# The last four heads' output products formed in the first group's attention, with its bias rows, spread weights and a table load placed elsewhere

**Profile.** How to read it: one execution, slowest core, us unless ns; L and a number is a source line. 1 busy time by engine, 2 the same in 40 slices (tenths; PEclk the granted TensorE clock), 3 DMA queues, 4 the chain that set the end, 5 groups by cost and what they waited for, 6 DMA issues and landing times. The chain is left out here.

```text
span 1840.6 us, 29072 instructions
## 1 busy us (share of the span) xinstructions
PE 1782.9 (97%) x10656; PEld 1415.8 (77%) x10656; DVE 926.1 (50%) x1575; ACT 630.8 (34%) x1096; POOL 703.8 (38%) x526
## 2 busy tenths in 40 slices
PE   6899999999999999999899988999999999999997
PEld 4577777777778777777777777888888888888885
DVE  3666667576566767566323883242423242333322
ACT  4333333334333434333223113333333333333332
POOL 2231323132131323123000045575757575747564
PEclk9999999999999999999999998999999999999999
DMA  7000102020010102020222116042305220522011
GB/s 270 24 1 30 41 7 63 7 64 1 33 37 18 53 6 64 7 71 5 74 100 93 65 69 201 0 114 91 68 0 137 91 46 0 137 91 46 0 23 23
DMA packets 68796, 104.49 MB, mean 57 GB/s; under 512 B 12528, under 2 KB 29680, under 8 KB 68720
## 3 DMA queue, kind: packets, MB, share of 16 engines
q1 hardware_dynamic: 53568, 76.85, 12.5%
q0 software_dynamic: 7200, 16.78, 5.1%
q10 hardware_dynamic: 7952, 9.73, 1.4%
HBM read 78.18 MB, written 25.17 MB: 56 GB/s over the span
## 5 line engine op out<-in xcount | busy, mean ns | idle before, releaser
L1922 DVE CAST hh<-hid 128x512 fp32r<-128x512 f32 x128 | 95.9, 749 | 431.9 <-ACT hid L1850 431.9
L1767 POOL TENSOR_TENSOR w1l<-w_raw,w1h 128x512 fp32r<-128x512 f32 x112 | 184.5, 1647 | 146.3 <-ACT w1h L1842 146.1
L466 POOL TENSOR_TENSOR prob<-prob,rinv 128x512 f32<-128x512 f32 x64 | 66.8, 1043 | 409.3 <-DVE rinv L726 409.3
L97 PE MATMUL bank_o<-Mh,mix_h 128*128 128x512 f32 x512 | 205.6, 401 | 2.3 <-DVE mix_l L697 1.4
L97 PE MATMUL e_h<-xh,w1h 128*128 (+1 forms) x512 | 200.8, 392 | 4.1 <-POOLq L1810 3.8
L97 PE MATMUL e_y<-w2h,hh 128*128 128x512 f32 x512 | 200.7, 392 | 1.2 <-DVE hl L1924 0.7
L99 PE MATMUL bank_o<-Mh,mix_l 128*128 128x512 f32 x512 | 199.9, 390 | 0.0
L99 PE MATMUL e_h<-xh,w1l 128*128 (+1 forms) x512 | 199.8, 390 | 0.0
L98 PE MATMUL e_h<-xl,w1h 128*128 (+1 forms) x512 | 199.7, 390 | 0.0
L98 PE MATMUL bank_o<-Ml,mix_h 128*128 128x512 f32 x512 | 199.7, 390 | 0.0
L98 PE MATMUL e_y<-w2l,hh 128*128 128x512 f32 x512 | 199.3, 389 | 0.0
(11 more groups left out here) (312 smaller groups left out, 3469.5 us busy)
## 6 DMA issues: line engine op xcount, KB each, us to landing
w_raw<-in_W_dram SPq DMA_DIRECT2D x56, 512.0 KB, 4.1
stage<-in_x_dram SPq DMA_DIRECT2D x8, 1024.0 KB, 5.9
x_res<-in_x_dram SPq DMA_DIRECT2D x32, 256.0 KB, 2.7
out_dram<-x_res SPq DMA_DIRECT2D x32, 256.0 KB, 2.0
flat_dram<-flat_sb ACTq DMA_DIRECT2D x32, 256.0 KB, 2.0
rows<-out_dram SPq DMA_DIRECT2D x4, 1024.0 KB, 5.3
stage<-in_W_dram SPq DMA_DIRECT2D x8, 512.0 KB, 5.4
x_res<-out_dram SPq DMA_DIRECT2D x3, 1024.0 KB, 5.0
```

What stands on the lines that cost most here:

```text
L97: nc.tensor.matmul(out, ah, bh, start=start and n == 0, stop=False)
L466: nc.gpsimd.tensor_tensor(prob[:, i % 2, :, :], prob[:, i % 2, :, :], rinv[:, :].unsqueeze(2).to_broadcast([P, HB, C]), ALU.mult).then_inc ...
L1767: nc.gpsimd.tensor_tensor(w1l[:, k, :, :], w1_at(pair, chunk), w1h[:, k, :, :].bitcast(F32), ALU.subtract).then_inc(S["w1_lo"], 1)
L1922: nc.vector.tensor_copy(hh[:, k, :], hid[:, k, :]).then_inc(S["h_hi"], 1)
```

**Old kernel.**

| | us |
|---|---|
| median of 3 runs | 1843.73 (1843.26 to 1846.33) |
| the profiled execution | 1842.45 |
| its span | 1840.6 |
| TensorE matmuls busy in the span | 1782.9 (97%) |
| VectorE busy | 926.1 (50%) |
| ScalarE busy | 630.8 (34%) |
| GpSimd busy | 703.8 (38%) |

**Computes.**

```
x = x + attn(cond(x, itok_B_0_7, weights, fside))
x = x + ffn(cond2(x, W, A, Bm, scalings, itok_B_0_6))
# cond:  out = einsum('bct,bcd->bdt', x, weights[subjects]) + bias[subjects][:, :, None]
# attn:  h = x @ WA + bA;  kv_lat, q_lat = split(h)
#        k_rope = rope(h @ WB + bB);  q_rope = rope(h @ WC + bC)
#        q = q_lat @ WUQ;  k = kv_lat @ WUK;  v = kv_lat @ WUV   (16 heads of 128)
#        scores over [q, q_rope] and [k, k_rope], causal, softmax
#        return heads @ WZ + bZ
```

**Patch.** Four things are done. The matmuls, high parts and low parts of `M` for heads 12 to 15 leave the last round of `absorb_weights`; they are done in the first front, two heads after the condition products and two after the latents, from tiles that outlive the first block (`upv_late`, `wz_late`). The first group's bias rows go from ahead of the condition products to behind the third of them, into `bank_o`. VectorE's share of the spreading follows the second round and not the third. The `attend` table (704 KB) and `bZ` (256 KB, one row to all partitions) are loaded by SyncE after the first x tile and not by ScalarE at the start; SyncE waits for them at the end of the block.

```
--- before.py
+++ after.py
@@ -124,13 +124,17 @@
             return ctx.enter_context(nc.semaphore(name))
 
         up = {n: sb(f"up_{n}", [P, NH * DH]) for n in "qkv"}
-        wz_own = sb("wz_raw", [P, 2, NPAIR, T])
-        wz = (K["stage"], K["x_res"], wz_own[:, 0, :, :], wz_own[:, 1, :, :])
+        wz_own = sb("wz_raw", [P, NPAIR, T])
+        wz = (K["stage"], K["x_res"], wz_own, K["wz_late"])
         wa = sb("wa_raw", [P, TC, 2 * L])
         wc = sb("wc_raw", [P, 2, DR * NH])
+        upT_q, upT_v = sb("upT_q", [P, 2, 512]), sb("upT_v", [P, 512])
+        sb("late", [P, 5 * 512])
+        upT_k = sb("upT_k", [P, 2, 512])
         wb = sb("wb_raw", [P, 2, DR])
         fside = sb("fside_raw", [2 * LOW, C])
-        upT = {n: sb(f"upT_{n}", [P, 2, 512]) for n in "qkv"}
+        upT = dict(q=(upT_q[:, 0, :], upT_q[:, 1, :]), k=(upT_k[:, 0, :], upT_k[:, 1, :]),
+                   v=(upT_v[:, :], K["upv_late"][:, :]))
         bank_t = {n: bank(f"w_t{n}") for n in "qkv"}
         bank_a = bank("w_a")
         bank_m = [bank(f"w_m{i}") for i in range(4)]
@@ -143,7 +147,7 @@
         t_mm = {n: sem(f"w_t{n}_mm") for n in "qkv"}
         t_ev = {n: sem(f"w_t{n}_ev") for n in "qkv"}
         a_mm, a_hi, a_lo = sem("w_a_mm"), sem("w_a_hi"), sem("w_a_lo")
-        m_mm, m_hi, m_lo = sem("w_m_mm"), sem("w_m_hi"), sem("w_m_lo")
+        m_mm, m_hi, m_lo = (K.sems[n] for n in ("m_mm", "m_hi", "m_lo"))
         s_hi, s_lo = sem("w_s_hi"), sem("w_s_lo")
         sum_mm = sem("w_sum_mm")
         zeroed = sem("w_zeroed")
@@ -172,11 +176,15 @@
             x_first = A["x"].rearrange("(g n j) c t -> g (j c) n t", n=NPAIR, j=2)[0]
             sp.wait_ge(m_mm, 4)
             sp.dma_start(K["stage"][:, :, :], x_first).then_inc(K.sems["x_in"], 16)
+            sp.dma_start(K["attend"][:, :], A["attend"]).then_inc(consts_in, 16)
+            with nc.allow_non_contiguous_dma(reason="one row to all partitions, once"):
+                sp.dma_start(K["bZ"][:, :], A["bZ"].partition_broadcast(P)).then_inc(consts_in, 16)
             sp.wait_ge(m_mm, 8)
             for t in range(NPAIR):
                 sp.dma_start(K["x_res"][:, t, :], x_first[:, t, :]).then_inc(K.xres_in[t], 16)
-
-        SMALL = 16 * 13
+            sp.wait_ge(consts_in, 48)
+
+        SMALL = 16 * 11
 
         @block.scalar
         def _(act):
@@ -190,8 +198,6 @@
                 act.dma_start(wb[:, :, :], A["WB"].rearrange("(c p) n -> p c n", p=P)).then_inc(small_in, 16)
                 act.dma_start(K["bA"][:, :], A["bA"].rearrange("(c p) -> p c", p=P)).then_inc(small_in, 16)
                 act.dma_start(K["bC"][:, :], A["bC"].rearrange("(c p) -> p c", p=P)).then_inc(small_in, 16)
-                act.dma_start(K["bZ"][:, :], A["bZ"].partition_broadcast(P)).then_inc(small_in, 16)
-                act.dma_start(K["attend"][:, :], A["attend"]).then_inc(small_in, 16)
                 act.dma_start(K["column"][:, :], A["column"]).then_inc(small_in, 16)
                 act.wait_ge(zeroed, 1)
                 for h in range(2):
@@ -201,7 +207,7 @@
                     act.wait_ge(t_mm[n], i + 1)
                     if i >= 2:
                         act.wait_ge(a_mm if n == "q" else m_mm, i - 1 if n == "q" else 4 * (i - 1))
-                    nc.scalar.copy(upT[n][:, i % 2, :], bank_t[n][:, :]).then_inc(t_ev[n], 1)
+                    nc.scalar.copy(upT[n][i % 2], bank_t[n][:, :]).then_inc(t_ev[n], 1)
 
             act.wait_ge(consts_in, 16)
             nc.scalar.activation(K["ones"][:, :], K.parts["ident"], ACT.Copy, scale=0.0, bias=1.0).then_inc(s_hi, 1)
@@ -211,7 +217,7 @@
                     transposed(i + 1)
                 act.wait_ge(a_mm, i + 1)
                 nc.scalar.copy(W["Ah"][:, 512 * i:512 * i + 512], bank_a[:, :]).then_inc(a_hi, 1)
-                for j in range(4):
+                for j in range(4 if i < HG - 1 else 0):
                     act.wait_ge(m_mm, 4 * i + j + 1)
                     nc.scalar.copy(W["Mh"][:, 4 * i + j, :], bank_m[j][:, :]).then_inc(m_hi, 1)
                 if i == 1:
@@ -251,7 +257,7 @@
                 dve.wait_ge(t_mm["k"], i + 1)
                 if i >= 2:
                     dve.wait_ge(a_mm, i - 1)
-                nc.vector.tensor_copy(upT["k"][:, i % 2, :], bank_t["k"][:, :]).then_inc(t_ev["k"], 1)
+                nc.vector.tensor_copy(upT["k"][i % 2], bank_t["k"][:, :]).then_inc(t_ev["k"], 1)
 
             transposed(0)
             for i in range(HG):
@@ -261,12 +267,12 @@
                 nc.vector.tensor_tensor(W["Al"][:, 512 * i:512 * i + 512], bank_a[:, :],
                                         W["Ah"][:, 512 * i:512 * i + 512].bitcast(F32),
                                         ALU.subtract).then_inc(a_lo, 1)
-                for j in range(4):
+                for j in range(4 if i < HG - 1 else 0):
                     h = 4 * i + j
                     dve.wait_ge(m_hi, h + 1)
                     nc.vector.tensor_tensor(W["Ml"][:, h, :], bank_m[j][:, :], W["Mh"][:, h, :].bitcast(F32),
                                             ALU.subtract).then_inc(m_lo, 1)
-                if i == 2:
+                if i == 1:
 
                     dve.wait_ge(small_in, SMALL)
                     nc.vector.tensor_scalar(K["sel"][:, :], K["subj"][:, :], K.parts["row"][0:2 * LOW, :], None,
@@ -303,15 +309,17 @@
                     pe.wait_ge(a_lo, i)
                 for j in range(4):
                     cols = slice(j * P, (j + 1) * P)
-                    last = nc.tensor.matmul(bank_a[:, cols], upT["k"][:, s, cols], upT["q"][:, s, cols],
+                    last = nc.tensor.matmul(bank_a[:, cols], upT["k"][s][:, cols], upT["q"][s][:, cols],
                                             start=True, stop=True)
                 last.then_inc(a_mm, 1)
                 pe.wait_ge(t_ev["v"], i + 1)
                 pe.wait_ge(wz_in[i], 16)
+                if i == HG - 1:
+                    break
                 for j in range(4):
                     if i >= 1:
                         pe.wait_ge(m_lo, 4 * (i - 1) + j + 1)
-                    nc.tensor.matmul(bank_m[j][:, :], upT["v"][:, s, j * P:(j + 1) * P], wz[i][:, j, :],
+                    nc.tensor.matmul(bank_m[j][:, :], upT["v"][s][:, j * P:(j + 1) * P], wz[i][:, j, :],
                                      start=True, stop=True).then_inc(m_mm, 1)
             pe.wait_ge(wa_in, 16)
             pe.wait_ge(t_ev["k"], HG)
@@ -376,12 +384,14 @@
         bank_s = ctx.enter_context(nc.psum_tensor("bank_s", [P, 2, 512], F32))
         bank_t, bank_o = bank("bank_t"), bank("bank_o")
         bank_m = [bank("bank_m0"), bank("bank_m1")]
+        bank_late = (*bank_m, bank_t, bank_o)
+        first_late = NH - 4
 
         names = """xres_biased wrap_ev bias_sel_ready bias_mm lb_ev cond_mm cond_hi cond_lo lat_mm lat_ev lat_hi lat_lo
             kvt_mm kvt_ev keys_mm qr_mm raw_ev swap_ev cos_ev sin_ev rope_done ka_mm ka_ev s_mm score_ev max_ev sub_ev
             exp_ev sum_ev inv_ev prob_ev pt_mm pt_ev mix0_mm mix1_mm mix0_hi mix1_hi mix0_lo mix1_lo wz_mm x2_ev""".split()
         S = {n: sem("at_" + n) for n in names}
-        S.update((n, K.sems[n]) for n in ("x_in", "wblk_ready"))
+        S.update((n, K.sems[n]) for n in ("x_in", "wblk_ready", "m_mm", "m_hi", "m_lo"))
         xres_in = K.xres_in
         x2_out = K.x2_out
 
@@ -507,11 +517,15 @@
 
         @block.scalar
         def _(act):
-            def latent_bias(g):
+            def late_hi(j):
+                act.wait_ge(S["m_mm"], first_late + j + 1)
+                nc.scalar.copy(W["Mh"][:, first_late + j, :], bank_late[j][:, :]).then_inc(S["m_hi"], 1)
+
+            def latent_bias(g, first=False):
 
                 act.wait_ge(S["bias_mm"], g + 1)
                 for i in range(2):
-                    nc.scalar.activation(lat_bias[i][:, :], bank_p[0][:, :], ACT.Identity, bias=K["bA"][:, i:i + 1],
+                    nc.scalar.activation(lat_bias[i][:, :], (bank_o if first else bank_p[0])[:, :], ACT.Identity, bias=K["bA"][:, i:i + 1],
                                          scale=K["colsum"][:, i:i + 1]).then_inc(S["lb_ev"], 1)
 
             def cond_hi(g, c):
@@ -562,11 +576,15 @@
                                    ).then_inc(S[("mix0_hi", "mix1_hi")[h]], 1)
 
             def first():
-                latent_bias(0)
                 for c in range(TC):
                     cond_hi(0, c)
+                latent_bias(0, first=True)
+                late_hi(0)
+                late_hi(1)
                 latent_hi(0, 0)
                 latent_hi(0, 1)
+                late_hi(2)
+                late_hi(3)
                 keys_raw(0)
                 for u in range(UB):
                     q_raw(0, u)
@@ -642,6 +660,11 @@
 
         @block.vector
         def _(dve):
+            def late_lo(j):
+                dve.wait_ge(S["m_hi"], first_late + j + 1)
+                nc.vector.tensor_tensor(W["Ml"][:, first_late + j, :], bank_late[j][:, :],
```

(33 more changed lines are left out.)

32 lines of the change are left out of this document (24 added, 8 removed).

**Estimate beforehand.** TensorE's matmuls were taken to bound the kernel, filling 97% of the span, with waits at the start. Gains of 2.4 + 3.1 + 2.0 less 1.3 gave 6.2 us off 1843.7: 1837.5 us, range 1834.8 to 1841.0.

**Effect.** Run time stayed within half a per cent, down by 0.24%.

The median is 1839.65 us (1838.82 to 1840.94, 13 runs), against 1843.66 us before (1842.16 to 1847.17, 13 runs): ratio 0.9976, 95% interval 0.9968 to 0.9984, 4.0 us faster. The traced executions have spans of 1838.3 us (the change) and 1840.6 us (before), 2.3 us apart. The traced execution of the kernel before took 1842.45 us, 1.2 us under its median; of 37 further executions of it, the 11 with a mean granted clock of 0.991 have a median of 1842.9 us and the 21 with 0.988 one of 1845.6 us.

What follows compares the result with a forecast made beforehand.

Steps and rivals of the forecast that it cites:

- Its premise: Whole kernel: TensorE's matmuls fill 97% of the span, so time taken from the start should reach the end unshortened.
- The failed step: End of first block: with fewer matmuls and low parts, and VectorE's spreading earlier, ScalarE's spreading is last, 3.1 us sooner.
- the three terms: Gains forecast at the kernel's start: early loads 2.4 us, end of first block 3.1 us, condition products 2.0 us.
- The bias rows, 2.0 us forecast: Condition products: no more wait for GpSimd's bias operand (some 1.3 us) and the 0.79 us bias matmul; 2.0 us gained.
- What comes back, 1.3 us forecast: After the block: late products stick out 0.4 us; bias matmul and an earlier first product at lower clock cost 0.9 us.
- The early loads, 2.4 us forecast: Kernel start: ScalarE's first copy about 4 us sooner, then full transfers bind; 0.96 MB ahead of the weights worth 2.4 us.
- The rival: No gain: table lands near 40 us, SyncE holds the barrier, late products double to 7 us; 1842 us (within 0.2%: 0.16).

**Why the prediction came out near, and which step of it was wrong.**

The forecast was 1837.5 us, 6.2 us faster, with a range of 1834.8 to 1841.0 us; measured were 1839.65 us, 4.0 us faster. Direction and range held. The sum did not, and one of its steps was wrong outright. That the total still came near is in part luck. The forecast put all 6.2 us into the start of the kernel; in two traces of the change the rotary keys, the end of that start, came 0.0 and 1.4 us sooner than before. Another 2.0 us lay at the barrier behind attention and in the routing front, which the forecast did not name. Its premise, that what is taken from the start reaches the end of attention whole, did hold: with VectorE's spreading put back the keys started 5.2 us sooner and the routing front 5.6 us, 0.35 of that at the barrier.

**The main cause of the outcome.** Three of the four parts (the late products, the bias rows, the loads) gain some 7 us together, and the fourth, spreading sooner, gives about 3 us of it back. With VectorE's spreading put back behind the third round and all else as in the change, the kernel took 1837.11 us, 7.1 us under the kernel before, where the change took 1839.95 us on the same chip. The early spreading alone on the kernel before made it 6.0 us slower (1850.29 against 1844.24 us). VectorE's four pieces of 64x64 took 6.37 us, where three took 0.19 us and one 0.31 us before, because GpSimd was writing the low parts of WA and WC (2.36 and 4.51 us) at the time: two of the pieces ended less than 0.1 us behind those two operations. Made to wait until the pieces were written, GpSimd left them at 194 ns at most, and the kernel took 1837.19 us.

**The failed step** was the end of the first block: "with VectorE's spreading done a round earlier, ScalarE's spreading is last, about 3.1 us sooner". It gave the moved pieces no cost at their new place and did not ask what ran beside them there. In the kernel before they stood behind GpSimd's WCl (31.6 to 36.2 us); a round earlier they stand under WAl and WCl, and the last round, which waits for VectorE behind them, started 4.7 us late. The block ended at 43.9 us (42.8 in a second trace), where it had ended at 43.1, and not near 40 us. With the spreading late it ended at 39.2 us, 3.9 us sooner than before; the first products of WUV and WZ were already 1.4 us sooner in that trace (17.02 against 18.41 us), so without the early spreading this step was worth about 2.5 us. The trace of before held a hint: `sel`, a small tensor_scalar with its inputs in SBUF, took 0.69 us beside WCl. It took 0.24 us in the change, where GpSimd was idle. The wrong step is the largest of the three terms, 3.1 us of gain for what moved the block's end by 0.3 us to the good in one trace and 0.8 us to the bad in the other.

The Trainium skill has this, in "SBUF — State Buffer", section "Who interferes with whom": GpSimd and VectorE share a pair of interfaces to SBUF, and whichever starts first keeps it for its whole instruction, the other "fully blocks". By that section a copy from SBUF in a two-port mode, and a tensor_tensor with both inputs in SBUF while GpSimd reads SBUF, fall under it, and an operation with at most one input in SBUF outside those modes does not. This case's traces agree: the copies were held up to 4436 ns, a tensor_tensor of a piece with itself up to 4441 ns, and the low parts, with one input in PSUM, ran at 2.47 us for four beside WCl. That the copies ran in a two-port mode, no run here shows.

**The bias rows, 2.0 us forecast.** The condition products were to wait no more for GpSimd's bias operand and the bias matmul. From the last piece of the block to the first condition product it took 2.1 us before and 0.46 us in the change: 1.6 us gained. Right in kind, 0.4 us too large.

**What comes back, 1.3 us forecast.** The late products, those of heads 12 to 15, and the bias matmul return between the condition products and the keys. From the first condition product to the rotary keys it took 15.67 us before, and 16.44 and 16.20 us in two traces of the change. So 0.5 to 0.8 us came back: the late products, 3.60 us in the block and 3.76 here, fit nearly whole into waits of 1.40 and 2.23 us. With the bias rows, and nothing else, they make the kernel 3.2 us faster (1841.33 against 1844.52 us).

**The early loads, 2.4 us forecast.** Moved alone, the loads of the table and bZ gave 2.6 us (1840.99 against 1843.57 us), but not by the forecast's road: ScalarE free 4 us sooner, and then transfers that bind. TensorE was busy 10.00 us of the ten from 20 us on, so they did not bind there. ScalarE's start did not come 4 us sooner either: the next load in its queue took 4.16 us to issue in place of 0.48. The first products of WUV and WZ start at 17.4 us in the mean of six traces with the loads moved (17.0 to 18.2) and at 18.1 us in four without (17.5 to 18.7): 0.7 us, which the spread nearly covers. The other difference lies 850 us further on. The barrier after attention kept TensorE idle 1.54 us and not 1.89, and in all six traces with the loads moved the routing front of 93 matmuls took 13.2 us at a granted clock of 0.87; in the four without, it took 14.8, 14.8, 14.8 and 16.5 us, at 0.77 and down to 0.69.

**What is shown and what is open of that.** Three waits that were already met, added to SyncE's part of the first block, moved no work and brought the idle time to 1.54 us and the median down by 1.4 us (1842.18 us; ratio 0.9987, interval 0.9977 to 0.9997). So the 0.35 us at the barrier hang on SyncE's own instructions in the first block and not on the loads; whether on their number or their place, and why, is not shown. In that kernel's trace the routing front still took 14.8 us, so the shorter idle is not what shortens the clock dip; why the moved loads go with the shorter dip in every trace stays open. It is some 1.6 us of the 2.3 us between the first two traces. Nor is the time behind the routing front fixed: from the first transposes of `rows` to the end, four traces took 923.0 to 923.3 us and six 924.5 to 924.9 us, and neither kind goes with one of the parts. So how much of the loads' 2.6 us comes from which place stays open.

**The rival** that the prediction named, the barrier held by the late table and the late products at the lower clock, did not come: the two halves of the late products took 1.88 us each, and ScalarE's spreading ended the block.

**What to carry to other kernels.**

Before an operation of VectorE that reads and writes SBUF is moved, look at what GpSimd runs at the new place, and let short pieces go ahead of its long operations or behind them, not under them. Products that nobody needs yet are worth moving into waits of the next stage (here 3.60 us of them cost 0.5 to 0.8 us there), while a load taken off an issuing engine frees it only if the next load in the queue doesn't inherit the time. With TensorE busy 97% of the span, compare two traces stage by stage before crediting the edit: 1.6 us of the 2.3 us between these two lay in the clock of a stage that nobody touched.

**What the runs showed of the hardware that had not been expected.**

- A 64x64 copy of VectorE went from 0.19 us to 4.44 us beside one GpSimd tensor_tensor of 4.51 us, and changing its kind to tensor_tensor left it at 4.44 us; ending the overlap brought it to 0.19 us.
- One load of 1 KB took ScalarE 4.16 us to issue in the place where one of 256 KB had taken 3.59 us (3.3 to 4.3 us over the six traces with that load moved), and 0.48 us in its own old place.
- TensorE's idle time at the end of attention fell by 0.35 us when instructions were added to SyncE's program 850 us earlier: 1.54 us in the seven traces with them, 1.89 or 1.90 us in the three without.
- The clock was granted at 0.51 of full speed from 36 to 50 us, after 4.92 us without a matmul in the last round; with that wait gone (spreading late), and 4.87 us idle at the end of the block in its place, the same stretch had 0.76:

```profile
36.00:50.00 14.00, 10.37 (x47) 8.65 (x48) 5.37 (x12) 5.48 (x11) 1.03 (x1) 0.76 0.18 60
```
